# Summing a residual on TensorE and taking the query product from the sum in feature order

**Trace summary.** One profiled execution on the slowest core, in us unless ns is written; L12 is line 12 of the kernel. 1 busy time (PEld: TensorE's weight loads), 2 busy tenths in 40 slices (PEclk: granted clock), 3 DMA queues, 4 the chain that ended last, 5 costly groups with the idle time before them and its releaser, 6 DMA issues.

```text
span 139.5 us, 1945 instructions
## 1 busy us (share of the span) xinstructions
PE 114.3 (82%) x590; PEld 81.5 (58%) x590; DVE 115.0 (82%) x326; ACT 83.4 (60%) x157; POOL 38.5 (28%) x59
## 2 busy tenths in 40 slices
PE   6999999999999989999999998785999300067990
PEld 4686768476565658777564877663878100044670
DVE  5799985998419999999768698779778899799872
ACT  3542495835765666987443514258978999860640
POOL 1009302320469900099200832632021002100100
PEclk9999999999999999999999999999999975557999
DMA  4996000001159722122000000000000000000004
GB/s 124 305 414 275 0 0 0 0 0 35 50 191 329 232 82 78 75 75 75 5 0 0 0 2 0 0 5 2 0 0 0 0 2 0 0 0 0 0 5 150
DMA packets 4413, 8.76 MB, mean 63 GB/s; under 512 B 417, under 2 KB 1825, under 8 KB 4146
## 3 DMA queue, kind: packets, MB, share of 16 engines
q1 hardware_dynamic: 4400, 8.62, 17.8%
q10 hardware_dynamic: 2, 0.00, 0.0%
HBM read 8.07 MB, written 0.56 MB: 62 GB/s over the span
## 4 chain that ended last, share of the span: by engine, by line
PE 40%; DVE 26%; issue 10%; DMA 10%; ACT 6%; POOL 4%; SPq 2%; DVEq 0%; POOLq 0%
DMA q_exp<-gates 6%; PE bank L1428 5%; PE bank L1380 4%; PE bank L1385 4%; PE bank L1414 4%; PE bank L1382 4%; PE bank L1288 3%; DMA stream<-in_x 3%; DVE amax_p L1159 2%; PE bank L1285 2%; POOL q_soft L484 2%; PE bank L1611 2%; PE bank L1270 2%; DVE amax_g L1150 2%; PE bank L1284 2%
## 5 line engine op out<-in xcount | busy, mean ns | idle before, releaser
L1264 PE MATMUL bank<-zero 128*128 128x256 f16 x112 | 18.1, 314 | 16.3 <-ACT ng L700 14.0
L560 ACT ACTIVATE hidden<-bank 128x512 f32<-128x512 f32 x32 | 18.5, 592 | 11.8 <-PE bank L1385 10.6
L1264 PEld LDWEIGHTS bank<-zero 128*128 128x128 f16 x112 | 12.2, 113 | 19.8 <-ACT ng L700 14.5
L1380 PE MATMUL bank<-xhi,we_hi 128*128 128x512 f32 x32 | 17.3, 540 | 0.0
L986 DVE TENSOR_TENSOR hidden<-hidden,q_exp 128x512 f32<-128x512 f32 x12 | 10.2, 877 | 4.8 <-DMA q_exp<-gates 2.9
L1382 PE MATMUL bank<-xhi,we_lo 128*128 128x512 f32 x32 | 12.6, 395 | 0.0
L1385 PE MATMUL bank<-xlo,we_hi 128*128 128x512 f32 x32 | 12.6, 405 | 0.0
L1428 PE MATMUL bank<-hidden,wexp 128*128 128x512 f32 x24 | 11.9, 592 | 0.0
L426 POOL TENSOR_TENSOR we_lo<-wexp,we_hi 128x256 fp32r<-128x256 f32 (+1 forms) x8 | 7.9, 1007 | 12.7 <-DVE gate L921 9.9
L566 ACT ACTIVATE high_parts<-hidden 128x512 fp32r<-128x512 f32 x12 | 7.6, 635 | 5.0 <-DVE hidden L986 4.9
L413 POOL TENSOR_TENSOR rstd<-var,neg_half 128x4 f32<-128x4 f32 x7 | 7.1, 1017 | 11.5 <-DVE var L752 11.5
(11 more groups left out here) (269 smaller groups left out, 297.9 us busy)
## 6 DMA issues: line engine op xcount, KB each, us to landing
wexp<-in_experts SPq DMA_DIRECT2D x2, 1024.0 KB, 8.5
q_exp<-gates SPq DMA_DIRECT2D x6, 256.0 KB, 3.2
q_soft<-gates SPq DMA_DIRECT2D x6, 256.0 KB, 3.6
wq<-in_lpbq SPq DMA_DIRECT2D x1, 576.0 KB, 10.5
stream<-in_x SPq DMA_DIRECT2D x2, 256.0 KB, 4.3
xn<-gates SPq DMA_DIRECT2D x1, 512.0 KB, 6.3
x<-gates SPq DMA_DIRECT2D x1, 512.0 KB, 7.2
pa<-in_packa SPq DMA_DIRECT2D x1, 325.0 KB, 3.1
```

The source lines that it names most:

```text
L560: act.activation(ge[p % NB][:, :], bank[4 + p % NB][:, :], ACT.Gelu).then_inc(gelu_done, 1)
L1264: mm(bank[b][:, 0:256], zero16[:, 0:128], zero16[:, 0:256], start=True, stop=True)
L1380: mm(out_, w_hi[e][:, k], half(xhi, h), start=True, stop=False)
```

**Timings so far.**

| quantity | us |
|---|---|
| median of three runs (lowest, highest) | 141.56 (141.3, 142.07) |
| the profiled execution, its own time | 141.18 |
| its span, from the first to the last instruction | 139.5 |
| PE busy, DVE busy, ACT busy, POOL busy | 114.3, 115.0, 83.4, 38.5 |

**Task.**

```python
x = x + jnp.tanh(g_xattn[0]) * _L0_xattn_ref(_layernorm(x), ctx_1024, ...)
x = x + jnp.tanh(g_ffn[0]) * _L0_ffn_ref(_layernorm(x), router_w, w1, w2)
x = x + jnp.tanh(g_xattn[1]) * _L1_xattn_ref(_layernorm(x), ctx_1024, ...)
x = x + jnp.tanh(g_ffn[1]) * _L1_ffn_ref(_layernorm(x), w_gate, w_up, w_down)
```

```python
for e in range(n_experts):
    h = gelu(tokens @ w1[e].T)
    out = out + gate[:, e:e + 1] * (h @ w2[e].T)
```

```python
q = softmax(_heads(_layernorm(x3) @ Wq.T + bq), axis=-1)
```

**Modification.** The tanh factor goes into the gates: ScalarE writes half_tg = (-tanh/2, +tanh/2) once, and `gates_of` uses these two columns where the constants -0.5 and 0.5 stood. The residual x2 is added by TensorE: in each of the four units of expert 3 (the first split expert) `experts_residual` adds two tiles of x2, multiplied by the identity, to bank 2 + h, between the second and the third pass. So yT is x3 in feature order, and since xT and yT are the same buffer, the query product and the later `residual` read it there. `add_experts`, the two sets of x3 transposes and the two copies into xT are gone. The transposes to token order stay, for the statistics alone, which read them from the bank. The orders on PE, DVE and POOL change as well.

```diff
@@ ScalarE, behind the tanh
+            act.wait_ge(tg_ready, 1)
+            for k, half_ in enumerate((-0.5, 0.5)):
+                act.activation(half_tg[:, k:k + 1], tg[:, G_FFN0:G_FFN0 + 1], ACT.Copy, scale=half_)\
+                    .then_inc(half_tg_ready, 1)
@@ ScalarE, behind the experts
                      kv_mm, k + 1, kv_raw_ready)
-                evac(half(xT, k), bank[6 + k][:, :], xT_mm, 5 + k, xT_ready)
@@ VectorE, gates_of
                 dve.wait_ge(ex_ready, h + 1)
-                step(dve.tensor_scalar(g1, th, -0.5, 0.5, ALU.mult, ALU.add))
-                m = step(dve.tensor_scalar(g2, th, 0.5, 0.5, ALU.mult, ALU.add))
+                dve.wait_ge(half_tg_ready, 2)
+                step(dve.tensor_scalar(g1, th, half_tg[:, 0:1], half_tg[:, 1:2], ALU.mult, ALU.add))
+                m = step(dve.tensor_scalar(g2, th, half_tg[:, 1:2], half_tg[:, 1:2], ALU.mult, ALU.add))
@@ VectorE, in place of add_experts and statistics(x3, h)
+            def experts_statistics(h):
                 dve.wait_ge(yN_mm, h + 1)
-                dve.scalar_tensor_tensor(out=tiles(x3, h).rearrange("p t d -> p (t d)"), in0=bank[4 + h][:, :],
...
+                for t in range(TILES):
+                    m = step(dve.bn_stats(stats[:, h, t, :], bank[4 + h][:, t * D:(t + 1) * D]))
+                dve.wait_ge(dve_step, m)
+                moments(h)
...
-            add_experts(0)
-            statistics(x3, 0)
+            experts_statistics(0)
             experts_sum(1)
-            add_experts(1)
-            statistics(x3, 1)
-            for h in range(HALVES):
-                q_values(h)
-                q_less_max(h)
+            q_values(0)
+            experts_statistics(1)
+            q_less_max(0)
+            q_values(1)
+            q_less_max(1)
@@ TensorE, y_unit
+            def experts_residual(h, which):
+                for t in which:
+                    mm(bank[2 + h][:, t * D:(t + 1) * D], x2[:, h * TILES + t, :], ident[:, :],
+                       start=False, stop=False)
...
-                                 h_lo[p % NB][:, :], start, stop, (lo_done, split_count(p)))
+                                 h_lo[p % NB][:, :], start, stop, (lo_done, split_count(p)),
+                                 (lambda: experts_residual(h, range(2 * c, 2 * c + 2))) if e == LATE + 1 else None)
@@ TensorE, behind the experts
-            key_products(0)
-            pe.wait_ge(x3_ready, 1)
-            transposes(bank[6], x3, 0).then_inc(xT_mm, 1)
+            query_products(0)
             experts_to_tokens(1)
-            key_products(1)
...
+            for k in range(BPH):
+                key_products(k)
+            query_products(1)
```

More of the change, by code:

```diff
@@ L115, in build @@
         tg = sb("tg", [128, 4])
+        half_tg = sb("half_tg", [128, 2])
         stats = sb("stats", [128, HALVES, TILES, 6])
@@ L271, in build @@
             sem, ("gelu_done", "gated", "hi_done", "lo_done", "y_done"))
-        yT_ready, yN_mm, x3_ready = map(sem, ("yT_ready", "yN_mm", "x3_ready"))
+        yT_ready, yN_mm = map(sem, ("yT_ready", "yN_mm"))
         q_mm, q_sub, qe_ready, qeT_mm, qeT_ready, inv_ready, qn_ready = map(
@@ L288, in build @@
         centre_ready, wqc_mm, wqc_ready, q_read = map(sem, ("centre_ready", "wqc_mm", "wqc_ready", "q_read"))
-        bias_in, g_read = map(sem, ("bias_in", "g_read"))
+        bias_in, g_read, half_tg_ready = map(sem, ("bias_in", "g_read", "half_tg_ready"))
         factor, floor_p_ready, floor_o_ready = map(sem, ("factor", "floor_p_ready", "floor_o_ready"))
@@ L469, in _ @@
             mask = head_mask[:, :, 0]
+            rstd_of(5)
             for k in range(BPH):
@@ L477, in _ @@
                                        ALU.mult)
-                rstd_of(5 + k)
+                if k == 0:
+                    rstd_of(6)
             pool.drain().then_inc(kv_ready, 1)
@@ L648, in _ @@
                 normalise_residual(h)
-            evac(half(xT, 0), bank[6][:, :], xT_mm, 7, xT_ready)
+            evac(half(xT, 0), bank[6][:, :], xT_mm, 5, xT_ready)
             act.wait_ge(mul_ready["x"], 1)
             for h in range(HALVES):
-                act.wait_ge(xT_mm, 7 + h)
+                act.wait_ge(xT_mm, 5 + h)
                 act.activation(half(xhi, h), bank[6 + h][:, :], ACT.Copy, scale=mul["x"][:, :]).then_inc(xq_ready, 1)
@@ L1030, in _ @@
                     experts_sum(0)
-            def add_experts(h):
+            def experts_statistics(h):
                 dve.wait_ge(yN_mm, h + 1)
-                dve.scalar_tensor_tensor(out=tiles(x3, h).rearrange("p t d -> p (t d)"), in0=bank[4 + h][:, :],
[L1036 to L1039, removed]
+                for t in range(TILES):
+                    m = step(dve.bn_stats(stats[:, h, t, :], bank[4 + h][:, t * D:(t + 1) * D]))
+                dve.wait_ge(dve_step, m)
+                moments(h)
             wide = [128, TILES * HEADS, HD]
@@ L1166, in _ @@
             scaled(floor["g"], mul["x"], QMIN_SCALE, steps[0])
-            dve.wait_ge(xT_ready, 5)
+            dve.wait_ge(xT_ready, 3)
             n = step(dve.tensor_scalar(half(nx, 0), half(xT, 0), mul["x"][:, :], None, ALU.mult))
@@ L1280, in normalised, with three @@
                 last.then_inc(xT_mm, 1)
-            def three(dst, whi, wlo, xh, xl, start, stop, low_ready=None):
+            def three(dst, whi, wlo, xh, xl, start, stop, low_ready=None, between=None):
                 mm(dst, whi, xh, start=start, stop=False)
                 mm(dst, wlo, xh, start=False, stop=False)
+                if between:
+                    between()
                 if low_ready:
@@ L1501, in key_products, with query_products @@
                 last.then_inc(kv_mm, 1)
+            def query_products(h):
+                pe.wait_ge(wqc_ready, 1)
+                pe.wait_ge(yT_ready, h + 1)
+                for t in range(TILES):
+                    last = mm(bank[h][:, t * D:(t + 1) * D], half(yT, h)[:, t * D:(t + 1) * D], wqc[:, :],
+                              start=True, stop=True)
+                last.then_inc(q_mm, 1)
             pe.wait_ge(const_late, 1)
             pe.wait_ge(wT_ready, IC)
-            key_products(0)
-            pe.wait_ge(x3_ready, 1)
-            transposes(bank[6], x3, 0).then_inc(xT_mm, 1)
+            query_products(0)
             experts_to_tokens(1)
-            key_products(1)
[L1511 to L1518, removed]
+            for k in range(BPH):
+                key_products(k)
+            query_products(1)
             pe.wait_ge(kv_raw_ready, BPH)
```

**Predicted.** Behind the experts, the start of `q_values(0)` and DVE's gapless work from there set the time. -1.64 + 0.1 + 0.05 + 0.05 = -1.44, from 141.18 to 139.74; with about half of 0.38 added, 139.9 us, range 139.0 to 141.2.

**Outcome.** Run time went down by 1.2%.

| quantity | before | changed |
|---|---|---|
| median of the runs, us (lowest, highest) | 141.66 (141.3, 142.07), 4 runs | 139.86 (139.31, 140.4), 4 runs |
| ratio of the runs (95% interval) | | 0.9878 (0.9842 to 0.9915) |
| profiled execution, its own time | 141.18 | 139.31 |
| its span | 139.5 | 137.6 |
| PE busy, DVE busy | 114.3, 115.0 | 113.8, 113.6 |

The kernel is 1.8 us faster by the medians, the ratio's interval leaves out 1, and the two profiled executions differ by 1.87.

A forecast was written before the change was run, and what follows sets the result against it.

The forecast's parts named there:

- the 0.2 us that I added for the median: Whole kernel: the runs' median was 0.38 us above the profiled execution; about half was added, taking 139.74 to 139.9.
- rival (d): Whole kernel: no piece costs anything, the profiled execution was typical, freed time may shorten a step; 139.3 us, chance 0.10.
- the residual: Expert 3's units on PE: eight float32 products, 1.82 us, mostly fill PE's waits for low parts; cost 0.1 us.
- PE's queue: PE before its transposes of exp(q): query product of half 1 gains only 1.44 against 1.64; 0.05 of possible 0.2 us.
- The relay: Behind the experts, PE to DVE: `q_values(0)` starts at 77.04, subtraction of half 0 at 80.45; both halves gain 1.64 us.
- The sixth power: POOL, behind kv of the first pair: runs 79.7 to 80.8, ready 0.3 us before `q_values(1)` at 81.06.
- POOL beside DVE: Subtraction of half 0 on DVE beside POOL's power: 0.05 us taken; 0.35 if the two exclude each other.
- The small pieces: half_tg in ScalarE's idle gap ahead of v0, constants from columns in `gates_of` (0.14 us): nothing, at most 0.1.

**Why the prediction was right.**

The forecast was 139.9 us and 139.86 was measured. In part that is luck of the 0.2 us that I added for the median: the working gave -1.44 for the profiled executions, and they differ by 1.87. The path moved as the prediction has it, but the pieces came out as in its rival (d): the residual, PE's queue and POOL, put at 0.2 together, cost nothing that is seen, and a step shifted unchanged became 0.16 shorter, so that the distance from the sum to the subtraction fell by 1.80. Point by point:

- **The relay.** `q_values(0)` was put at 77.04 and is at 76.99; the subtraction at 80.45 and is at 80.24; `q_values(1)` at 81.06 and is at 80.85. Of the missing 0.21, 0.05 is the start. The rest, 0.16, is in terms that I sized by copying distances of the old order. `q_values` was priced at 1.14 with the maximum, which needs its result, behind it; now the statistics, which don't, start 1.04 after it. That is 0.10. The statistics, priced at 1.53, took 1.50 (78.03 to 79.53), and the maximum, priced at 0.74, took 0.71. Before, the maximum started 0.03 after the end of `q_values` (81.34, 81.37); now the statistics start 0.09 ahead of it (78.12, 78.03). So independent work between two dependent operations hid about 0.1 us at this place.
- **The residual.** The lags expected after the first and the last unit were 0.23 and 0.36; 0.22 and 0.32 were seen, counted from the start of the stage. "The cost is between 0 and 0.36; I take 0.1": none was seen. The runs with the residual alone and without it show that directly, to within some 0.2 us, the run in expert 5 shows that the cover is what made it free, and the run with more passes shows that the cover is now gone.
- **The sixth power** ran 79.74 to 80.74, as worked out (79.7 to 80.8). The margin to `q_values(1)` was 0.11 and not 0.3, since DVE was faster than I thought.
- **PE's queue.** I had added 0.05 of a possible 0.2. The residual's passes ended in time and PE stood 0.29 before the transposes, so it cost nothing here; the run with the order alone shows that it can.
- **POOL beside DVE.** I had added 0.05 of a possible 0.35 or more. The subtraction began at 80.24 inside the power (79.74 to 80.74) and took 0.69, as before. The Trainium skill, page SBUF — State Buffer, section SBUF: two separate sides, says that whichever of the two instructions starts first has the shared port pair for the whole instruction. By that the subtraction would have waited for the power. It did not, and this is a second place, after the earlier trace rows, where the rule is not seen for a power of 128x4. Beside kv's products the subtraction took 0.86 and 0.87; that agrees with it.
- **The small pieces.** half_tg fits into the idle gap ahead of v0, which is now 0.50 us in place of 0.83. The two operations in `gates_of` take 0.28 us each with two constants from columns, more than the 0.23 I took. From the difference of the logits to the second gates are 1.70 us (33.30 to 35.00) in place of 1.56. That is not quite inside PE's cover, as I had it: from its last pass ahead of the transposes of the gates to these are 0.35 us (34.98 to 35.33) in place of 0.23 (35.15 to 35.38), so PE stands 0.12. What it costs in the end can't be told from profiles whose early part varies by more.

**What to carry to other kernels.**

Look for where an engine stands waiting inside a long busy stage, and put there what would otherwise lie on a relay between engines: the same eight products cost nothing in one expert and 1.4 us in another. A change of order can be worth little alone and much together with a change of form, so test it alone before crediting it. When an experiment costs more than its order explains, look at the granted clock of TensorE first: in the run with the statistics first it was half of the loss at the reciprocal (0.75 of 1.50 us).

**What the runs showed of the hardware.**

- In the one profile of the run with the statistics first, a gap of 1.03 us on TensorE, which had been busy for 1.94 of the 2 us from 80 to 82, was followed by a granted clock of 0.50, the 1.2 GHz level, for about three microseconds. With the gap filled by eight products of zeros the clock read 1.00 and the median was 140.78 in place of 141.46 us. Gaps of 0.29 and 0.33 us there left it at 1.00. But a gap of that length is not enough by itself: each profile of this document, before, changed and edited, has one of 1.07 or 1.08 us between 94 and 99 us, and the granted clock was 1.00 around it every time. The page TensorE: Matmul & The Clock Gate of the Trainium skill, section The HAM clock gate, says that the clock is gated after idleness and that the point at which it changes varies between runs. By its rule on idle gaps, though, the one of 1.03 us would have been harmless; here the profile decides. The run without the filler spreads from 140.5 to 141.72 in ten executions, with it from 140.38 to 140.96 in six; that the fast ones of the ten kept their clock is a reading and not shown.
- A product of float32 with 128 columns is two passes, and each flows at 0.11 us among passes of the split kind, with a new stationary tile for every product and no loss seen at the switch: four passes 0.44 us (L1425 at 48.26 in the chain of the changed kernel).
- From the first gating of half 0 to the sum of half 1 are 38.93 or 38.94 us in five profiles and 39.14 to 39.17 in six others, each group with and without the residual, while that gating itself starts between 36.92 and 37.95. Absolute times of two profiles should not be subtracted without an anchor near the stage.
